# A graph network's out-degree count: one-hots split between VectorE and ScalarE, counts kept in one PSUM bank

## The diff under test

ScalarE makes the upper one-hots of the first five tiles of each group: for each tile one instruction takes the absolute difference between the lane numbers and the edge's upper part (f32, 128x100), and one instruction for all five then takes max(0, 1 - difference). It waits for its own differences before that. VectorE makes the lower one-hots as before and the upper ones of three tiles; the lane numbers that it compares with are now f32 in PSUM in place of bf16 in SBUF. TensorE sums all 208 groups in one PSUM bank, opened and closed by a product with zeros, and VectorE copies the counts out once in place of adding every group's.

```diff
--- before.py
+++ after.py
@@ -372,54 +372,75 @@
 def out_degrees(nc, z, m):
 
 
-    NPT = z.node_tiles
+    NPT, OWN = z.node_tiles, 5
     with Phase(nc) as ctx:
         def sb(name, shape, dt=F32):
             return ctx.enter_context(nc.sbuf_tensor(name, shape, dt))
 
-        low, high = sb("low1", [P, 2, G, P], BF16), sb("high1", [P, 2, G, NPT], BF16)
+        low, high, none = sb("low1", [P, 2, G, P], BF16), sb("high1", [P, 2, G, NPT], BF16), sb("none1", [P, P], BF16)
         low_t, high_t = sb("low_t", [P, z.tiles], BF16), sb("high_t", [P, z.tiles], BF16)
-        ps = [ctx.enter_context(nc.psum_tensor(f"ps_deg{i}", [P, NPT], F32)) for i in range(2)]
-        hot_ready = [ctx.semaphore(f"hot_ready{i}") for i in range(2)]
-        summed = [ctx.semaphore(f"summed{i}") for i in range(2)]
-        added, cast = ctx.semaphore("hist_added"), ctx.semaphore("hist_cast")
+        minus_t, size = sb("minus_t", [P, z.tiles]), sb("size1", [P, 2, OWN, NPT])
+        ps, ps_lane = (ctx.enter_context(nc.psum_tensor(n, [P, 512], F32)) for n in ("ps_deg", "ps_deg_lane"))
+        low_ready, high_ready, summed = ([ctx.semaphore(f"{n}{i}") for i in range(2)] for n in ("low_ready", "high_ready", "summed"))
+        sized = ctx.semaphore("hist_sized")
+        ready, counted, kept = ctx.semaphore("hist_ready"), ctx.semaphore("hist_counted"), ctx.semaphore("hist_kept")
         block = ctx.enter_context(nc.Block())
 
         @block.vector
         def _(v):
-            nc.vector.tensor_copy(low_t[:, :], m.src_lo[:, :]).then_inc(cast, 1)
-            nc.vector.tensor_copy(high_t[:, :], m.src_hi[:, :]).then_inc(cast, 1)
-            nc.vector.memset(m.deg[:, :, :], 0.0).then_inc(added, 1)
-            v.wait_ge(cast, 2)
+            nc.vector.memset(none[:, :], 0.0)
+            nc.vector.tensor_copy(ps_lane[:, 0:P], m.lane[:, :])
+            nc.vector.tensor_copy(low_t[:, :], m.src_lo[:, :])
+            nc.vector.tensor_scalar(minus_t[:, :], m.src_hi[:, :], -1.0, None, ALU.mult)
+            nc.vector.tensor_copy(high_t[:, :], m.src_hi[:, :]).then_inc(ready, 1)
+            nc.vector.memset(m.deg[:, :, :], 0.0).then_inc(kept, 1)
+            v.wait_ge(ready, 1)
 
             def run(f):
-                if a := f(1):
-                    v.wait_ge(summed[a.par], a.rnd + 1)
-                    lanes = lambda n: m.lane_bf[:, 0:n].unsqueeze(1).to_broadcast([P, G, n])
-                    nc.vector.tensor_tensor(low[:, a.par, :, :], lanes(P), bc(cols(low_t, a.no * G, G), P), ALU.is_equal)
-                    nc.vector.tensor_tensor(high[:, a.par, :, :], lanes(NPT), bc(cols(high_t, a.no * G, G), NPT), ALU.is_equal).then_inc(hot_ready[a.par], 1)
-                if g := f(0):
-                    v.wait_ge(summed[g.par], g.rnd + 2)
-                    v.wait_ge(added, g.no + 1)
-                    nc.vector.tensor_tensor(m.deg[:, 0, :], m.deg[:, 0, :], ps[g.par][:, :], ALU.add).then_inc(added, 1)
-
-            pipeline(v, z.groups, 1, run)
-            v.wait_ge(added, z.groups + 1)
+                a = f(0)
+                v.wait_ge(summed[a.par], a.rnd + 1)
+                nc.vector.tensor_tensor(low[:, a.par, :, :], ps_lane[:, 0:P].unsqueeze(1).to_broadcast([P, G, P]), bc(cols(low_t, a.no * G, G), P), ALU.is_equal)
+                nc.vector.tensor_tensor(high[:, a.par, OWN:G, :], ps_lane[:, 0:NPT].unsqueeze(1).to_broadcast([P, G - OWN, NPT]),
+                                        bc(cols(high_t, a.no * G + OWN, G - OWN), NPT), ALU.is_equal).then_inc(low_ready[a.par], 1)
+
+            pipeline(v, z.groups, 0, run)
+            v.wait_ge(counted, 1)
+            v.wait_ge(kept, 1)
+            nc.vector.tensor_copy(m.deg[:, 0, :], ps[:, 0:NPT]).then_inc(kept, 1)
+            v.wait_ge(kept, 2)
+
+        @block.scalar
+        def _(act):
+            act.wait_ge(ready, 1)
+
+            def run(f):
+                a = f(0)
+                for k in range(OWN):
+                    last = nc.scalar.activation(size[:, a.par, k, :], m.lane[:, 0:NPT], ACT.Abs, bias=cols(minus_t, a.no * G + k, 1))
+                last.then_inc(sized, 1)
+                act.wait_ge(sized, a.no + 1)
+                act.wait_ge(summed[a.par], a.rnd + 1)
+                nc.scalar.activation(high[:, a.par, 0:OWN, :], size[:, a.par, :, :], ACT.Relu, bias=1.0, scale=-1.0).then_inc(high_ready[a.par], 1)
+
+            pipeline(act, z.groups, 0, run)
 
         @block.tensor
         def _(pe):
+            pe.wait_ge(ready, 1)
             for par in range(2):
                 pe.sem_inc(summed[par], 1)
+            nc.tensor.matmul(ps[:, 0:NPT], none[:, :], none[:, 0:NPT], start=True, stop=False)
 
             def run(f):
                 g = f(0)
-
-                pe.wait_ge(hot_ready[g.par], g.rnd + 1)
+                pe.wait_ge(low_ready[g.par], g.rnd + 1)
+                pe.wait_ge(high_ready[g.par], g.rnd + 1)
                 for k in range(G):
-                    last = nc.tensor.matmul(ps[g.par][:, :], low[:, g.par, k, :], high[:, g.par, k, :], start=(k == 0), stop=(k == G - 1))
+                    last = nc.tensor.matmul(ps[:, 0:NPT], low[:, g.par, k, :], high[:, g.par, k, :], start=False, stop=False)
                 last.then_inc(summed[g.par], 1)
 
             pipeline(pe, z.groups, 0, run)
+            nc.tensor.matmul(ps[:, 0:NPT], none[:, :], none[:, 0:NPT], start=False, stop=True).then_inc(counted, 1)
 
 
 def inverse_roots(nc, z, m, which):
```

## The program it belongs to

```python
out_deg = jnp.clip(jax.ops.segment_sum(ones, src, num_segments=n), 1.0)
h = feature * (out_deg ** (-0.5))[:, None]
h_self = jax.ops.segment_sum(h[src], dst, num_segments=n)
...
```

## Where the time went without the edit

| what | value |
|---|---|
| time, median of 3 runs | 12360.9 us (12351.03 to 12380.38) |
| the profiled execution | 12365.59 us, span 12363.8 us |
| the stretch of the count, 136.70 to 598.00 us | 461.30 us |
| VectorE busy in it | 459.30 us (626 instructions) |
| TensorE busy in it, products | 176.39 us (1,664 products) |
| ScalarE busy in it | 0.54 us |
| GpSimd busy in it | 0.00 us |
| granted TensorE clock in it | 0.50 of full speed |

### One profiled run, no edit

The page is one execution under the profiler, slowest core; times in us unless marked ns, Lnnn a source line. Parts: engine busy times, 40 slices in busy tenths (PEclk is TensorE's granted clock), DMA queues, the critical chain, the costliest instruction groups (busy, mean ns, idle before and its releaser), DMA issues. The chain is left out here.

```text
span 12363.8 us, 179127 instructions
## 1 busy us (share of the span) xinstructions
PE 7540.5 (61%) x45014; PEld 6074.1 (49%) x45015; DVE 6557.2 (53%) x20011; ACT 3615.5 (29%) x7724; POOL 8388.5 (68%) x8580
## 2 busy tenths in 40 slices
PE   2345555554222222477777776888888778888886
PEld 1244444443111111466666664666666546666664
DVE  7954454444222222544444446555555557777776
ACT  0000000003000000311111115666666556666665
POOL 0067777765777777677777765777777547777773
PEclk6566666666555555655555557777778778777777
DMA  1021112113212122422222223222222222222222
GB/s 45 10 76 52 52 52 52 52 49 97 53 52 53 52 53 52 117 65 65 65 65 65 65 59 108 70 70 69 70 70 70 57 60 71 70 70 71 70 70 70
DMA packets 546053, 789.11 MB, mean 64 GB/s; under 512 B 202335, under 2 KB 387167, under 8 KB 545805
## 3 DMA queue, kind: packets, MB, share of 16 engines
q0 software_dynamic: 280224, 595.14, 18.8%
q1 hardware_dynamic: 252510, 186.06, 5.4%
q10 hardware_dynamic: 13200, 6.56, 0.2%
HBM read 722.36 MB, written 71.15 MB: 64 GB/s over the span
## 5 line engine op out<-in xcount | busy, mean ns | idle before, releaser
L682 POOL DMA_INDIRECT s_rows<-table,s_idx x3328 | 3150.6, 947 | 1688.6 <-issue 1013.5
L626 POOL DMA_INDIRECT c_rows<-table,c_idx x3328 | 3272.3, 983 | 1291.2 <-issue 1047.4
L707 PE MATMUL s_ps_slot<-s_rows,s_hot 128*64 128x129 f32 (+1 forms) x6656 | 823.2, 427 | 2556.1 <-DMA s_rows<-table,s_idx 2556.1
L1429 POOL DMA_INDIRECT so_rows<-table,so_idx x1664 | 1736.4, 1044 | 520.2 <-issue 506.8
L707 PEld LDWEIGHTS s_ps_slot<-s_rows,s_hot 128*64 128x64 f32 x6656 | 659.2, 223 | 2652.5 <-DMA s_rows<-table,s_idx 1787.7
L2417 PEld LDWEIGHTS c_ps<-c_w,c_act_t 128*128 128x128 f32 x6656 | 1268.0, 293 | 851.3 <-issue 467.6
L2417 PE MATMUL c_ps<-c_w,c_act_t 128*128 128x128 f32 x6656 | 1373.4, 390 | 428.5 <-DVE c_act_t L2312 428.2
L762 DVE TENSOR_TENSOR acc<-acc,s_ps_turn 128x64 f32 x832 | 184.7, 222 | 2567.8 <-PE s_ps_turn L718 1528.9
L665 ACT COPY s_by_slot<-s_ps_slot 128x129 f32<-128x129 f32 (+1 forms) x416 | 111.1, 267 | 4031.5 <-PE s_ps_slot L707 4031.5
L2410 PE MATMUL c_ps<-c_attr_t,c_w 50*128 50x512 f32 x1664 | 950.0, 697 | 388.4 <-ACT c_attr_t L2468 289.7
L2491 DVE TENSOR_TENSOR c_filt<-c_ps,c_b 128x512 f32<-128x512 f32 x832 | 536.5, 686 | 1001.1 <-DMA c_rows<-table,c_idx 982.6
(11 more groups left out here) (353 smaller groups left out, 12604.9 us busy)
## 6 DMA issues: line engine op xcount, KB each, us to landing
c_attr<-in_edge_attr SPq DMA_DIRECT2D x414, 200.0 KB
s_rows<-table,s_idx POOLq DMA_INDIRECT x3328
c_rows<-table,c_idx POOLq DMA_INDIRECT x3328
so_rows<-table,so_idx POOLq DMA_INDIRECT x1664
so_loc_t<-loc_rows SPq DMA_DIRECT2D x208, 128.0 KB
n_x<-x SPq DMA_DIRECT2D x75, 256.0 KB, 3.7
x<-n_out POOLq DMA_DIRECT2D x75, 256.0 KB, 3.1
table<-n_tab POOLq DMA_DIRECT2D x50, 256.0 KB, 3.1
```

The lines of the kernel that those rows point to most:

```text
L626: pool.indirect_dma_start(out=out[:, g.par, k, :], out_offset=None, in_=table[:, :], in_offset=bass.IndirectOffsetOnAxis(ap=idx[:, g.par, ...
L682: pool.indirect_dma_start(out=rows_[:, g.slot, k, 0:D], out_offset=None, in_=table[:, :], in_offset=bass.IndirectOffsetOnAxis(ap=idx[:, g. ...
L707: ins_ = nc.tensor.matmul(ps_slot[s.par][q * SLOTS:(q + 1) * SLOTS, 0:W], hot[:, s.slot, t, :], rows_[:, s.slot, t, :], start=k == 0, stop ...
L1429: pool.indirect_dma_start(out=rows_[:, g.slot, k, :], out_offset=None, in_=m.table2[:, :], in_offset=bass.IndirectOffsetOnAxis(ap=idx[:, g ...
```

## A guess before measuring

VectorE paced the count at 2.20 us a group; afterwards ScalarE, slightly slower, would give 1.64. Saving 0.56 us 208 times is 116 us, less about 2 of added costs: 12,247 us, 8 times in 10 between 12,212 and 12,305.

## Timing with the edit

Slower: a run takes 0.85% more time than it did.

The changed kernel takes 12463.02 us (median of 3 runs, 12462.91 to 12480.73), against 12360.9 us before: 1.0085 times as long, with a 95% interval of 1.0061 to 1.0108. It is slower by 102 us, where I had forecast 12,247 us and a gain.

The account below looks back on a forecast made before the run.

Parts of the forecast that it names:

- ScalarE's group: In the count, ScalarE's work per group: 1.83 us end to end, 1.43 with overlap, plus 0.1 to 0.2 waiting; estimated 1.64.
- wait for its own results: In ScalarE's group, the wait for its own differences was put at some 0.1 to 0.2 us.
- the last step: In ScalarE's group, the instruction over 500 columns for all five tiles was put at 0.635 us.
- the way I named for the time to end on the other side: In the count, differences at 0.32 us without overlap: ScalarE 2.39 us per group, kernel about 12,400 us; slower overall: 0.03.
- the price of a difference: On ScalarE in the count: 0.14 us fixed plus about 1 ns a column, 0.24 us per difference.
- 116: Saving forecast for the count, in us: 0.56 us per group, 208 times, before about 2 us of added costs.
- an overlap of 0.1 us: In ScalarE's group, the four inner differences overlap by about 0.1 us each, taking 1.83 us to 1.43.
- The count lies between two barriers: The count stands alone between two barriers, so what it loses the whole kernel loses.
- VectorE's new share: In the count, VectorE needs 1.13 us for lower one-hots and about 0.38 for 300 upper elements: 1.51 us per group.
- Lanes in PSUM: VectorE's compares in the count keep their rate with PSUM lanes: about 1.04 ns per element plus 0.07 us.
- TensorE stayed off the path: In the count before the change, TensorE was taken to wait, busy 176 of 461 us.
- the rival for the pace: In the count, ScalarE competes with VectorE to set the group's pace and is slightly the slower engine at 1.64 us.

## Review

### Why the prediction was wrong

**The cause.** The changed kernel is slower because ScalarE reloads its function table in every turn of the count's loop. The trace after has 104 loads of 1.283 us, one for each two groups, where the kernel before had none in the count. With one line that asks for the table ahead of the loop, and nothing else changed, a single load is left, the count falls from 572.5 to 424.9 us (459.8 before the change), and the kernel takes 0.9977 times as long as before it (interval 0.9966 to 0.9988) where the change as written takes 1.0085 times as long. That is about 148 us for the loads, more than the 102 us that the change lost.

**The step that failed first: ScalarE's group had a term missing.** I reckoned ScalarE's share of a group as five absolute differences, a wait for its own results and the last step (max(0, 1 - difference) for all five), and estimated 1.64 us; it measured 2.745. The load was not in the sum at all, nor in the way I named for the time to end on the other side, which was dearer differences and came to 12,400 us. Measured, the load cost 1.41 us per turn of the loop, which is two groups, so 0.71 per group. The rows of the kernel before held a warning that I passed over: most ScalarE phases carry a load of 1283 ns of their own, and eight of them ask for it by name ahead of their work, which the new loop did not. One of the eight has a loop of 208 groups and a single load:

```profile
L1527 ACT ACT_TABLE_LOAD x1 | 1.3, 1283 | 3.9 <-PEq L105 3.9
```

I did not ask where the load of a phase stands if its first function stands inside a loop.

The Trainium skill, page "ScalarE: Activation LUTs", section "What ACT_TABLE_LOAD costs", gives about 1283 ns for the load; the trace agrees to the nanosecond. It also gives about 2.66 us for each switch to a different set, drain included. Here each turn had a single load, at the same line, so the set did not change between turns, and the load cost 1.41 us a turn all told.

**The second step: the price of a difference.** I took 0.14 us fixed and 1 ns a column from a plain copy of 129 columns and an activation of 400 without a per-partition bias, so 0.24 us each, less some overlap. Measured, a difference lasts 0.362 us and starts the next after 0.27. With the bias as a constant in place of a pointer it lasts 0.270 us and starts the next after 0.175; with the pointer at a fixed address it stays at 0.362. So the pointer costs 92 ns per instruction, the register arithmetic for its address nothing. Over five differences that is 0.47 us (1.44 against 0.97), and ScalarE sets the pace at 2.04 us a group even with the load gone. That is why the split without the load gains only 35 us of the count, not 116.

A hint of that price stood in the trace before. Two rows of 128x32 there, one without and one with a per-partition bias, differ by the same 92 ns (229 and 321), though they are not the same function:

```profile
L1553 ACT ACTIVATE so_msg<-so_e 128x32 f32<-128x32 f32 x208 | 47.7, 229 | 967.9 <-DVE so_e L1621 967.9
L1558 ACT ACTIVATE so_a_e<-so_rows,low 128x32 f32<-128x32 f32 x208 | 66.8, 321 | 395.9 <-DMA so_rows<-table,so_idx 395.9
```

The Trainium skill, page "ScalarE: Activation LUTs", section "What ACT_TABLE_LOAD costs", also says that each per-partition pointer operand adds about 93 ns, that such an activation takes 280 ns + 0.833 ns per element, and that neighbours overlap by about 93 ns. For 100 columns that is an estimate of 363 ns, and 270 from start to start; the traces agree with both (362 and 270).

One term of the sum was right by luck: I took an overlap of 0.1 us from VectorE's records in the count before, but the ones that I named overlap by 0.26 (361.41 + 1.39 - 362.54). ScalarE's differences did overlap by 0.09.

**What was right.** The count lies between two barriers, and what it lost the kernel lost: 112.7 us in the count, 102 us in the whole. VectorE's new share was put at 1.51 us a group, and with the load hoisted and ScalarE made quicker by the constant bias it ran at 1.52 and 1.62 us in turn without waiting. Lanes in PSUM did not slow it, and TensorE stayed off the path. ScalarE was rightly named as the rival for the pace; its price was wrong, and by enough to decide the sign: 2.745 us a group against 2.20. Only with the load hoisted and the constant bias, which leaves ScalarE's part of the counts out, was the count as short as forecast: 328 us, against 208 x 1.64 + 2 = 343.

The terms close. Of the 1.10 us by which a group came out above my 1.64, the load is 0.71. The other 0.40 is a balance, read with the load hoisted: the five differences took 1.44 us where my sum has 0.80, but the next difference started 0.53 after the last step in place of 0.635, and the wait for its own results was 0.03 and 0.11 in turn in place of 0.2, a term for which I had no row. Times 208 the 1.10 is 229 us. The kernel came out 216 us above the forecast; the phases outside the count were 15.5 us shorter in the execution profiled after the change, without a known cause.

### What to carry to other kernels

Before you move work to ScalarE inside a hardware loop, ask where its table load will stand: read the count of the table loads in the trace against the number of turns, and ask for the table ahead of the loop if they match. Price the small instructions with rows of the same kind of operands; a per-partition bias is dear on short rows, 92 ns of 362 here at 100 columns. When the work of one engine is split over two, reckon both shares before choosing the split: here five tiles in eight left ScalarE at 2.04 us against VectorE's 1.5 to 1.6. By an estimate from the same rows (0.27 us less for a difference and about 0.1 for its 100 columns of the last step, 0.1 more on VectorE) four tiles would bring both near 1.67 us; no run tried it.

### What the runs showed of the hardware

- The table was loaded anew in each of 104 turns though only two functions, absolute value and max with zero, ran there and nothing else used ScalarE between them. One load ahead of the loop, of the table that other phases use for logarithms, served the whole count.
- A load of 1.283 us delayed its turn by 1.41 us: without it the turn went from 5.49 to 4.08 us. The load began 0.02 us after the last step had ended (362.82), where a difference begins 0.09 us before that end.
- A per-partition pointer as bias made a 128x100 activation 92 ns longer (362 against 270), and a register-computed address for it made no difference (362 with and without). Two 128x32 activations of another phase, one with such a bias and one of another function without, differ by 92 ns as well (321 against 229).
- VectorE compares bf16 columns with f32 lanes in PSUM at the rate of bf16 lanes in SBUF: lower to upper part in 1.14 us after, 1.13 before.
